# Second layer's messages: edge weight in a float32 one-hot instead of a product split into bf16 parts

## The chip, the cores and the metric

The kernel runs on one core of a Trainium2 chip. The metric is the device time of one execution in microseconds (us); times of several runs are given as their median. A profile is one execution recorded by the hardware profiler. Its engines are PE (TensorE's matmuls; PEld is its weight loads), DVE (VectorE), ACT (ScalarE), POOL (GpSimd) and SP (SyncE).

## The reference, cut to what matters

A graph network of four layers on 3125 nodes with 48 features and 100,000 edges that are sorted by their target node. Each layer normalizes `x`, takes the positive part, computes something along the edges, and adds it to `x`. The change touches the second layer only:

```
h1  = relu(einsum('ni,rij->nrj', h, weight1) + bias1)
h2  = einsum('nrj,rjo->nro', h1, weight2)      # a 48-vector for each node and each of 8 relations
msg = h2[src, edge_type] * edge_weight         # one row gathered for each edge, times a number
agg = segment_sum(msg, dst)                    # summed over the edges of a target node
x   = x + relu(agg + bias2)
```

## The kernel before

The work runs in stages on one core. The first stage builds a count matrix of the graph (`adj`, to about 490 us), the second uses it for layer one (to about 640 us). Then TensorE computes `h2` and SyncE writes it to a table in HBM, `msg_table`, with one row of 48 float32 for each node and relation. The **message stage** of layer two follows, which the change is about, then ten propagations of layer three, then the edge network of layer four, whose gathers (L496) have the same form as those of the message stage.

The message stage goes through the edges in 196 groups of 512. A group is 4 tiles of 128 edges, one edge to a partition. The nodes that a group's edges point at fall into one window of 128 nodes. For each group:

1. ScalarE copies the 4 index columns into a slot of `IDX` (`stage1`, L831 to L833). It waits for `s_seg`, the count of groups that TensorE has finished.
2. GpSimd issues 4 indirect transfers (L484), one for a tile, that bring 128 rows of 48 float32 into slot `k` of `GM`. There are 4 slots, so the gathers of a group wait only for the group four before it. Each transfer raises `s_gath[k]`.
3. VectorE (`message1`, L1120) makes a 128 by 128 one-hot for each tile (L1124: 1 where the edge's target is the node of that column, in bf16), and then waits for the gathers. It multiplies the rows by the edge weights (`norm_c`, L1127) and splits the float32 product into three bf16 parts whose sum is the product: copy, subtract, copy, subtract (L1129 to L1135), with a wait for itself between any two. Then it raises `s_woh`.
4. TensorE (`segments`, L633) waits for `s_woh` and multiplies the 4 one-hots with the 3 parts each: 12 bf16 matmuls into one PSUM bank (L638). It raises `s_seg`.
5. VectorE adds the bank to the window's place in the accumulator `ACC` (`add1`, L1143).

The first 32 groups (`PEEL`) are written out one by one, because TensorE, VectorE and ScalarE build the transposed half of `adj` between them (`transpose_pairs`, `upper_blocks`, `lower_blocks`) and TensorE sums its rows (`degrees`). The other 164 groups are a loop of 41 times 4. Each engine runs its own queue in its written order, and semaphores alone order the engines against each other. When the last group is added, VectorE alone goes on: it joins the accumulator's halves, adds to `x` and normalizes (L1192 to L1218), and then layer three begins on TensorE (L585).

Of the scratch buffer `scr`, `OH1` holds the one-hots of two groups, `GP` the parts of two groups, `WM` and `WMR` the product and its rest.

Of the kernel before, what the change touches and what calls it, by code (L numbers as in the profile page):

```python
# [39 lines left out]
P = 128  # L40
# [71 lines left out]
def gnn(nc, x_d, src_d, dst_d, ea_d, et_d, ew_d, w1_d, w2_d, b1_d, b2_d, lap_d, mf_d,  # L112
        m1_d, mb1_d, m2_d, mb2_d, m3_d, mb3_d, out_d):
    ctx = ExitStack()
    with ctx:
# [3 lines left out]
        def sem(name):  # L119
            return ctx.enter_context(nc.semaphore(name))  # L120
# [96 lines left out]
        IDX = scr[:, 768:784].bitcast(U32).rearrange("p (s c) -> p s c", s=4)  # L217
        OH1 = scr[:, 784:1296].bitcast(BF16).rearrange("p (s t c) -> p s t c", s=2, t=4)
        WM = scr[:, 1296:1488].rearrange("p (t f) -> p t f", t=4)
        GP = scr[:, 1488:2064].bitcast(BF16).rearrange("p (s t j f) -> p s t j f", s=2, t=4, j=3)  # L220
        ACC = scr[:, 2064:2064 + NW * D]
        B2R = scr[:, 4512:4512 + D]
        REL1 = scr[:, 4560:4560 + NC]
        TILE1 = scr[0:1, 5344:5344 + NG].bitcast(I32)
        WMR = scr[:, 5540:5732].rearrange("p (t f) -> p t f", t=4)
        JOIN = scr[:, 0:1200].rearrange("p (q f) -> p q f", f=D)
# [84 lines left out]
        s_shift3 = sem("s_shift3")  # L311
        v_msg = sem("v_msg")
        v_mlp = sem("v_mlp")
# [187 lines left out]
        def _(pe):  # L501
# [130 lines left out]

            def segments(k, g):  # L633
                pe.wait_ge(s_woh, g + (k + 1))
                pe.wait_ge(s_acc, g + (k + 1))
                for t in range(4):
                    for j in range(3):
                        last = nc.tensor.matmul(psum[:, 4 + k % 2, 0:D], lhsT=OH1[:, k % 2, t, :],  # L638
                                                rhs=GP[:, k % 2, t, j, :], start=(t == 0 and j == 0), stop=(t == 3 and j == 2))
                last.then_inc(s_seg, 1)  # L640


            for j in range(PEEL):
                if j < PEEL - 4:
                    for n in range(BEFORE[j], BEFORE[j + 1]):
                        transpose_pairs(1, n, *CH[n])
                else:
                    pe.wait_ge(s_tx, 2 * len(CH))
                    pe.wait_ge(s_ty, 2 * LOWER[-1])
                    degrees((j - PEEL + 4) * NT // 4, (j - PEEL + 5) * NT // 4)  # L650
                if j:
                    segments((j - 1) % 4, (j - 1) // 4 * 4)
            segments(3, PEEL - 4)

# [3 lines left out]
            with pe.Fori(PEEL // 4, NG // 4) as i:  # L658
                for k in range(4):
                    segments(k, pe.snap(i * 4))  # L660
            with pe.If(most > 1):
                with pe.Fori(0, most // 2) as p:
                    with pe.Fori(0, NG // 4) as i:
                        g = pe.snap(p * NG + i * 4 + NG)
                        for k in range(4):
                            segments(k, g)

# [255 lines left out]
        def _(dve):  # L923
# [195 lines left out]

            def message1(k, c, g, m, used):  # L1120

                dve.wait_ge(s_seg, g + (k + 3))
                for t in range(4):
                    vec.tensor_scalar(OH1[:, k % 2, t, :], iota_256[:, 0:P], REL1[:, cut(c + (4 * k + t), 1)], None, ALU.is_equal)  # L1124
                dve.wait_ge(s_gath[k], used)
                parts = GP[:, k % 2, :, :, :]
                vec.tensor_tensor(WM, GM[:, k, :].rearrange("p (t f) -> p t f", t=4), bc(norm_c[:, cut(c + 4 * k, 4)]), ALU.mult).then_inc(v_msg, 1)  # L1127
                dve.wait_ge(v_msg, m + (5 * k + 1))
                vec.tensor_copy(parts[:, :, 0, :], WM).then_inc(v_msg, 1)  # L1129
                dve.wait_ge(v_msg, m + (5 * k + 2))  # L1130
                vec.tensor_tensor(WMR, WM, parts[:, :, 0, :], ALU.subtract).then_inc(v_msg, 1)
                dve.wait_ge(v_msg, m + (5 * k + 3))
                vec.tensor_copy(parts[:, :, 1, :], WMR).then_inc(v_msg, 1)
                dve.wait_ge(v_msg, m + (5 * k + 4))
                vec.tensor_tensor(parts[:, :, 2, :], WMR, parts[:, :, 1, :], ALU.subtract).then_inc(v_msg, 1)  # L1135
                dve.wait_ge(v_msg, m + (5 * k + 5))
                dve.sem_inc(s_woh, 1)  # L1137

# [6 lines left out]
            for j in range(PEEL):  # L1145
                k, g = j % 4, j // 4 * 4
                if j < PEEL - 4:
                    for n in range(BEFORE[j], BEFORE[j + 1]):
                        upper_blocks(1, n, *CH[n])
                message1(k, 4 * g, g, 5 * g, (j // 4 + 1) * 64)  # L1150
                if k == 1:
                    dve.load(base, TILE1[0:1, g:g + 4])
                if j:
                    add1((j - 1) % 4, (j - 1) // 4 * 4)
# [14 lines left out]
            def groups(i, g):  # L1169
                dve.load(base, TILE1[0:1, bass.ds(i * 4, 4)])  # L1170
                m, used = dve.snap(g * 5), dve.snap(g * 16 + 64)
                for k in range(4):
                    message1(k, i * 16, g, m, used)
                    add1(k, g)
# [210 lines left out]
```

## Time and profile before

| | |
|---|---|
| median of 3 runs | 3199.85 us (3198.3 to 3207.13) |
| the profiled execution | 3203.86 us, of which the profile's span is 3202.0 us |
| busy: PE, PEld | 2083.5 us, 1413.3 us |
| busy: DVE | 1962.1 us |
| busy: POOL | 1528.8 us |
| busy: ACT | 874.7 us |
| message stage, first to last gather issue | 716.0 to 1706.8 us |

Busy time is a sum over stages in which other engines set the pace. What counts for the message stage is which engine has no gaps in it.

### The profile page before, as it was taken

What the parts mean: (1) busy time and instruction counts of PE and PEld (TensorE: products, weight loads), DVE (VectorE), ACT (ScalarE), POOL (GpSimd) and SP (SyncE); (2) the same over time, 40 slices, a digit from 0 to 9 for tenths busy, and PEclk for the clock granted to TensorE, in tenths of its full rate; (3) what the DMA queues carried; (4) which work ended last, traced back from release to release, by engine and by line L of the source; (5) the groups of instructions that cost most, each with busy time, mean ns of one, the idle gap of its engine ahead of it and who ended that gap; (6) DMA issues with size and microseconds to landing.
All of it is one profiled execution on the core that took longest, in us unless ns stands there. A gap on an engine that the chain in (4) does not pass through costs nothing.

```text
span 3202.0 us, 70445 instructions
## 1 busy us (share of the span) xinstructions
PE 2083.5 (65%) x19658; PEld 1413.3 (44%) x19709; DVE 1962.1 (61%) x6961; ACT 874.7 (27%) x1954; POOL 1528.8 (48%) x1618
## 2 busy tenths in 40 slices
PE   4888888975511111111113999997888888888887
PEld 2444447954511111111113999995444444444443
DVE  7888887536655554555556666666555555555555
ACT  3777775022200000000000000003444444444443
POOL 4000000007777777777772000004777777777774
PEclk9999998976555555555556999997999999999998
DMA  1000000011111111111110000002333333233332
GB/s 28 0 0 0 0 0 2 3 64 20 21 20 20 19 20 20 20 20 19 20 19 8 2 2 2 2 4 50 52 52 52 52 52 52 52 52 52 52 52 38
DMA packets 201946, 81.66 MB, mean 26 GB/s; under 512 B 147816, under 2 KB 201432, under 8 KB 201824
## 3 DMA queue, kind: packets, MB, share of 16 engines
q0 software_dynamic: 50176, 38.64, 8.4%
q1 hardware_dynamic: 151648, 41.21, 6.3%
q8 instruction: 100, 1.64, 0.2%
q14 instruction: 22, 0.18, 0.0%
HBM read 73.17 MB, written 6.53 MB: 25 GB/s over the span
## 4 chain that ended last, share of the span: by engine, by line
POOL 33%; PE 31%; issue 24%; DVE 5%; ACT 3%; DMA 2%; POOLq 1%; ACTq 0%; DVEq 0%; SPq 0%
POOL scr L484 17%; POOL adj L496 16%; PE psum L590 13%; PE psum L536 6%; PE psum L544 5%; PE psum L585 2%; DMA scr<-msg_table,scr 2%; ACT adj L797 1%; ACT adj L807 1%; PE psum L627 1%; PE psum L618 1%; DVE adj L937 1%; PE psum L567 1%; PE psum L692 0%; PE psum L714 0%
## 5 line engine op out<-in xcount | busy, mean ns | idle before, releaser
L484 POOL DMA_INDIRECT scr<-msg_table,scr x784 | 752.1, 959 | 903.8 <-issue 897.4
L496 POOL DMA_INDIRECT adj<-node_table,adj x784 | 744.5, 950 | 721.6 <-issue 706.0
L638 PE MATMUL psum<-scr 128*128 128x48 bf16 x2352 | 128.2, 214 | 789.1 <-DVEq L1137 789.1
L638 PEld LDWEIGHTS psum<-scr 128*128 128x128 bf16 x2352 | 102.7, 116 | 817.1 <-DVEq L1137 817.1
L590 PE MATMUL psum<-scr,adj 128*128 128x144 bf16 x6600 | 414.5, 226 | 0.0
L590 PEld LDWEIGHTS psum<-scr,adj 128*128 128x128 f16 x6600 | 412.9, 98 | 0.0
L536 PE MATMUL psum<-scr 128*128 128x312 f16 (+1 forms) x1568 | 322.4, 290 | 45.3 <-ACT adj L797 38.2
L797 ACT ACTIVATE adj<-psum 128x312 f32 (+1 forms) x784 | 312.9, 432 | 132.5 <-PE psum L544 132.5
L1002 DVE TENSOR_SCALAR scr<-iota_code,scr 128x600 f16<-128x600 f16 x784 | 259.5, 373 | 49.1 <-PE psum L536 40.5
L833 ACT COPY scr<-idx_msg 128x4 uint32 (+1 forms) x196 | 37.7, 194 | 907.6 <-PE psum L638 905.6
L1303 DVE CAST adj<-psum 128x192 bf16<-128x192 f32 x196 | 70.1, 358 | 300.6 <-PE psum L730 300.6
L544 PE MATMUL psum<-adj,identh 128*128 x784 | 236.1, 301 | 13.2 <-issue 3.9
L714 PE MATMUL psum<-adj 64*128 64x512 f32 x392 | 221.5, 645 | 0.8 <-ACT adj L894 0.8
L1127 DVE TENSOR_TENSOR scr<-scr,norm_c 128x192 f32<-128x192 f32 x196 | 71.6, 365 | 234.5 <-DMA scr<-msg_table,scr 234.5
L724 PE MATMUL psum<-adj 128*128 128x512 f32 x392 | 211.8, 622 | 0.0
L907 ACT ACTIVATE adj<-psum,adj 128x512 f32<-128x512 f32 x196 | 134.7, 687 | 253.3 <-PE psum L724 232.4
L708 PE MATMUL psum<-ident,adj 128*64 128x128 f32 x784 | 118.2, 273 | 121.2 <-DMA adj<-node_table,adj 61.7
L900 ACT ACTIVATE adj<-psum,adj 128x512 f32<-128x512 f32 x196 | 134.8, 688 | 226.2 <-PE psum L717 226.2
L730 PE MATMUL psum<-adj 128*128 128x48 f32 x1568 | 194.1, 267 | 0.8 <-ACT adj L907 0.8
L730 PEld LDWEIGHTS psum<-adj 128*128 128x128 f32 x1568 | 190.6, 192 | 1.8 <-ACT adj L907 1.6
L536 PEld LDWEIGHTS psum<-scr 128*128 128x128 f16 x1568 | 132.4, 97 | 110.7 <-DVE scr L1004 50.9
L1124 DVE TENSOR_SCALAR scr<-iota,scr 128x128 bf16<-128x128 f16 x784 | 146.5, 288 | 33.9 <-issue 33.0
(216 smaller groups left out, 3036.6 us busy)
## 6 DMA issues: line engine op xcount, KB each, us to landing
adj<-rel_rows SPq DMA_DIRECT2D x196, 128.0 KB
scr<-msg_table,scr POOLq DMA_INDIRECT x784, 2.4
adj<-node_table,adj POOLq DMA_INDIRECT x784
adj<-in_edge_attr_dram SPq DMA_DIRECT2D x390, 16.0 KB
msg_table<-scr SPq DMA_DIRECT2D x25, 192.0 KB, 1.8
node_table<-adj SPq DMA_DIRECT2D x1, 600.0 KB, 5.3
x<-in_x_dram SPq DMA_DIRECT2D x1, 576.0 KB
out_dram<-x SPq DMA_DIRECT2D x2, 288.0 KB
```

What stands on the lines that cost most here:

```text
L484: pool.indirect_dma_start(out=GM[:, k, t * D:(t + 1) * D], out_offset=None, in_=msg_table, in_offset=bass.IndirectOffsetOnAxis(ap=IDX[:, k ...
L496: pool.indirect_dma_start(out=G3[:, k, t, 0:D], out_offset=None, in_=node_table, in_offset=bass.IndirectOffsetOnAxis(ap=IDX3[:, k, t:t + 1 ...
L536: last = nc.tensor.matmul(psum[:, 4 + 2 * (k % 2) + h, 0:(q1 - q0) * WIN], lhsT=OHR[:, (2 * k + t) % RING, :], rhs=OHQ[:, (2 * k + t) % RI ...
L544: nc.tensor.matmul(psum[:, 4 + 2 * (k % 2) + h, 0:(q1 - q0) * WIN], lhsT=identh2[:, :], rhs=adj3[:, q0:q1, bass.ds(b, WIN)], start=False, ...
L590: last = nc.tensor.matmul(psum[:, 3 + (b - 1) % 5, (m - m0) * PART:(m - m0 + 1) * PART], lhsT=adj_blk[:, q, m, :], rhs=parts[:, q, :, :], ...
L638: last = nc.tensor.matmul(psum[:, 4 + k % 2, 0:D], lhsT=OH1[:, k % 2, t, :], rhs=GP[:, k % 2, t, j, :], start=(t == 0 and j == 0), stop=(t ...
L714: nc.tensor.matmul(psum[:, k % 2, :], lhsT=W1AC[0:64, :], rhs=GT[0:64, k % 2, :], start=True, stop=False)
L724: nc.tensor.matmul(psum[:, 2 + k % 2, :], lhsT=W2M, rhs=R1[:, k % 2, :], start=True, stop=True).then_inc(s_z2, 1)
L730: last = nc.tensor.matmul(psum[:, 5, t * D:(t + 1) * D], lhsT=R2[:, k % 2, t * P:(t + 1) * P], rhs=W3M, start=True, stop=True)
L797: nc.scalar.activation(adj3[:, q0:q1, bass.ds(b, WIN)], psum[:, 4 + 2 * (k % 2) + h, 0:(q1 - q0) * WIN].rearrange("p (q c) -> p q c", c=WI ...
L1002: vec.tensor_scalar(OHQ[:, (2 * k + t) % RING, :], iota_code[:, :], code_c[:, bass.ds(i * (2 * UNR) + (2 * k + t), 1)], None, ALU.is_equal)
L1124: vec.tensor_scalar(OH1[:, k % 2, t, :], iota_256[:, 0:P], REL1[:, cut(c + (4 * k + t), 1)], None, ALU.is_equal)
```

## The change

`message1` becomes `one_hot1`. The one-hot is float32 now, and the instruction that makes it takes a second operation: compare with the target, then multiply with the edge weight. So the entry of an edge is its weight instead of 1. The product, the four instructions of the split, their waits and their buffers are gone. VectorE no longer waits for the gathers; TensorE does, in `segments`, and multiplies the float32 one-hot with the gathered float32 rows themselves: 4 float32 matmuls for a group. `sem_inc(s_mark, 1)` raises a semaphore that nobody waits for.

```
-        OH1 = scr[:, 784:1296].bitcast(BF16).rearrange("p (s t c) -> p s t c", s=2, t=4)
-        WM = scr[:, 1296:1488].rearrange("p (t f) -> p t f", t=4)
-        GP = scr[:, 1488:2064].bitcast(BF16).rearrange("p (s t j f) -> p s t j f", s=2, t=4, j=3)
+        OH1 = scr[:, 784:1808].rearrange("p (s t c) -> p s t c", s=2, t=4)
...
-        WMR = scr[:, 5540:5732].rearrange("p (t f) -> p t f", t=4)
...
-            def segments(k, g):
+            def segments(k, g, used):
                 pe.wait_ge(s_woh, g + (k + 1))
+                pe.wait_ge(s_gath[k], used)
                 pe.wait_ge(s_acc, g + (k + 1))
+                pe.sem_inc(s_mark, 1)
                 for t in range(4):
-                    for j in range(3):
-                        last = nc.tensor.matmul(psum[:, 4 + k % 2, 0:D], lhsT=OH1[:, k % 2, t, :],
-                                                rhs=GP[:, k % 2, t, j, :], start=(t == 0 and j == 0), stop=(t == 3 and j == 2))
+                    last = nc.tensor.matmul(psum[:, 4 + k % 2, 0:D], lhsT=OH1[:, k % 2, t, :],
+                                            rhs=GM[:, k, t * D:(t + 1) * D], start=(t == 0), stop=(t == 3))
                 last.then_inc(s_seg, 1)
...
-            def message1(k, c, g, m, used):
+            def one_hot1(k, c, g):
 
                 dve.wait_ge(s_seg, g + (k + 3))
                 for t in range(4):
-                    vec.tensor_scalar(OH1[:, k % 2, t, :], iota_256[:, 0:P], REL1[:, cut(c + (4 * k + t), 1)], None, ALU.is_equal)
-                dve.wait_ge(s_gath[k], used)
-                parts = GP[:, k % 2, :, :, :]
-                vec.tensor_tensor(WM, GM[:, k, :].rearrange("p (t f) -> p t f", t=4), bc(norm_c[:, cut(c + 4 * k, 4)]), ALU.mult).then_inc(v_msg, 1)
-                dve.wait_ge(v_msg, m + (5 * k + 1))
-                vec.tensor_copy(parts[:, :, 0, :], WM).then_inc(v_msg, 1)
-                dve.wait_ge(v_msg, m + (5 * k + 2))
-                vec.tensor_tensor(WMR, WM, parts[:, :, 0, :], ALU.subtract).then_inc(v_msg, 1)
-                dve.wait_ge(v_msg, m + (5 * k + 3))
-                vec.tensor_copy(parts[:, :, 1, :], WMR).then_inc(v_msg, 1)
-                dve.wait_ge(v_msg, m + (5 * k + 4))
-                vec.tensor_tensor(parts[:, :, 2, :], WMR, parts[:, :, 1, :], ALU.subtract).then_inc(v_msg, 1)
-                dve.wait_ge(v_msg, m + (5 * k + 5))
-                dve.sem_inc(s_woh, 1)
+                    last = vec.tensor_scalar(OH1[:, k % 2, t, :], iota_256[:, 0:P], REL1[:, cut(c + (4 * k + t), 1)], norm_c[:, cut(c + (4 * k + t), 1)], ALU.is_equal, ALU.mult)
+                last.then_inc(s_woh, 1)
```

## Rows read from the trace of the kernel before

**Rows 1.** The page: busy time, then busy tenths in 40 slices of the span.

```profile
PE 2083.5 (65%) x19658; PEld 1413.3 (44%) x19709; DVE 1962.1 (61%) x6961; ACT 874.7 (27%) x1954; POOL 1528.8 (48%) x1618
...
DVE  7888887536655554555556666666555555555555
...
POOL 4000000007777777777772000004777777777774
```

**Rows 2.** The page: the chain that ended last, as shares of the span.

```profile
POOL 33%; PE 31%; issue 24%; DVE 5%; ACT 3%; DMA 2%; POOLq 1%; ACTq 0%; DVEq 0%; SPq 0%
```

**Rows 3.** Groups of instructions, message stage: count | busy us, mean ns | idle before, releaser.

```profile
L484 POOL DMA_INDIRECT scr<-msg_table,scr x784 | 752.1, 959 | 903.8 <-issue 897.4 <-ACT scr L833 6.4
L1124 DVE TENSOR_SCALAR scr<-iota,scr 128x128 bf16<-128x128 f16 x784 | 146.5, 288 | 33.9 <-issue 33.0
L638 PE MATMUL psum<-scr 128*128 128x48 bf16 x2352 | 128.2, 214 | 789.1 <-DVEq L1137 789.1
L1127 DVE TENSOR_TENSOR scr<-scr,norm_c 128x192 f32<-128x192 f32 x196 | 71.6, 365 | 234.5 <-DMA scr<-msg_table,scr 234.5
L567 PE MATMUL psum<-onesh,adj 128*128 128x1 f16 x625 | 17.3, 165 | 0.6 <-ACT adj L807 0.6
```

**Rows 4.** Timeline of POOL: first and last of 784 gather issues (start, length).

```profile
716.01 1.10 POOL L484 DMA_INDIRECT scr<-msg_table,scr  x1 [665.09 <-issue]
...
1705.82 0.95 POOL L484 DMA_INDIRECT scr<-msg_table,scr  x1 [0.30 <-issue]
```

**Rows 5.** Timeline around two gather issues in the written-out groups.

```profile
732.87 0.36 DVE L1127 TENSOR_TENSOR scr<-scr,norm_c 128x192 f32<-128x192 f32 x1 [1.16 <-DMA scr<-msg_table,scr]
732.97 1.07 POOL L484 DMA_INDIRECT scr<-msg_table,scr  x1 [0.30 <-issue]
...
734.24 0.36 DVE L1135 TENSOR_TENSOR scr<-scr 128x192 bf16<-128x192 f32 x1
734.35 1.07 POOL L484 DMA_INDIRECT scr<-msg_table,scr  x1 [0.30 <-issue]
```

**Rows 6.** Timeline in the loop: a group's last gather, one-hots, product, a copy.

```profile
1005.89 0.95 POOL L484 DMA_INDIRECT scr<-msg_table,scr  x1 [0.30 <-issue]
...
1007.10 0.77 DVE L1124 TENSOR_SCALAR scr<-iota,scr 128x128 bf16<-128x128 f16 x4 [0.78 <-issue]
1007.15 0.95 POOL L484 DMA_INDIRECT scr<-msg_table,scr  x1 [0.30 <-issue]
...
1008.50 0.36 DVE L1127 TENSOR_TENSOR scr<-scr,norm_c 128x192 f32<-128x192 f32 x1 [0.63 <-DMA scr<-msg_table,scr]
...
1009.58 0.26 DVE L1133 CAST scr<-scr 128x192 bf16<-128x192 f32 x1
1009.65 1.00 POOL L484 DMA_INDIRECT scr<-msg_table,scr  x1 [0.30 <-issue]
```

**Rows 7.** Timeline of a gather issue that begins inside a train of one-hots.

```profile
1494.84 0.74 DVE L1124 TENSOR_SCALAR scr<-iota,scr 128x128 bf16<-128x128 f16 x4
1495.25 0.98 POOL L484 DMA_INDIRECT scr<-msg_table,scr  x1 [0.30 <-issue]
```

**Rows 8.** Line L1124: duration ns min/median/max, first and last start.

```profile
L1124 DVE TENSOR_SCALAR scr<-iota,scr x784: 241/254/483, 718.5 to 1706.7; 128x128 bf16<-128x128 f16 x196
```

**Rows 9.** Timeline ahead of the stage: float32 matmuls, 4 to each copy L1107.

```profile
656.76 4.58 PE L627 MATMUL psum<-scr 128*128 128x96 f32 x20
...
658.82 0.56 DVE L1107 COPY scr<-psum 128x384 f32<-128x384 f32 x1 [1.14 <-PE psum L627]
...
660.52 0.56 DVE L1107 COPY scr<-psum 128x384 f32<-128x384 f32 x1 [1.15 <-PE psum L627]
```

**Rows 10.** Float32 matmuls of layer four, 48 columns: the group.

```profile
L730 PE MATMUL psum<-adj 128*128 128x48 f32 x1568 | 194.1, 267 | 0.8 <-ACT adj L907 0.8
```

**Rows 11.** Windows: us, busy by engine (PE first), then the granted clock (0.60, 0.50).

```profile
714.00:880.00 166.00, 90.81 (x1572) 81.97 (x1573) 106.48 (x367) 41.87 (x82) 125.31 (x127) 0.60 0.13 20
...
880.00:1700.00 820.00, 107.98 (x1954) 86.53 (x1951) 415.47 (x1642) 32.65 (x163) 621.52 (x652) 0.50 0.13 20
```

**Rows 12.** Timeline: the last group of the message stage.

```profile
1709.64 0.36 DVE L1127 TENSOR_TENSOR scr<-scr,norm_c 128x192 f32<-128x192 f32 x1 [2.71 <-DMA scr<-msg_table,scr]
...
1711.48 0.66 PE L638 MATMUL psum<-scr 128*128 128x48 bf16 x12 [5.62 <-DVEq L1137]
1712.32 0.20 DVE L1143 TENSOR_TENSOR scr<-scr,psum 128x48 f32 x1 [0.95 <-PE psum L638]
```

More of the change, by code:

```diff
@@ L311, in gnn @@
         s_shift3 = sem("s_shift3")
-        v_msg = sem("v_msg")
         v_mlp = sem("v_mlp")
@@ L651, in _ @@
                 if j:
-                    segments((j - 1) % 4, (j - 1) // 4 * 4)
-            segments(3, PEEL - 4)
+                    segments((j - 1) % 4, (j - 1) // 4 * 4, ((j - 1) // 4 + 1) * 64)
+            segments(3, PEEL - 4, PEEL // 4 * 64)
             pe.wait_ge(s_coef, 1)
@@ L659, in _ @@
                 for k in range(4):
-                    segments(k, pe.snap(i * 4))
+                    segments(k, pe.snap(i * 4), pe.snap(i * 64 + 64))
             with pe.If(most > 1):
@@ L665, in _ @@
                         for k in range(4):
-                            segments(k, g)
+                            segments(k, g, pe.snap(g * 16 + 64))
             with pe.Fori(0, K // 2) as i:
@@ L1149, in _ @@
                         upper_blocks(1, n, *CH[n])
-                message1(k, 4 * g, g, 5 * g, (j // 4 + 1) * 64)
+                one_hot1(k, 4 * g, g)
                 if k == 1:
@@ L1170, in groups @@
                 dve.load(base, TILE1[0:1, bass.ds(i * 4, 4)])
-                m, used = dve.snap(g * 5), dve.snap(g * 16 + 64)
                 for k in range(4):
-                    message1(k, i * 16, g, m, used)
+                    one_hot1(k, i * 16, g)
                     add1(k, g)
```

## The prediction

> **What bounds the kernel now.** I read the page first: by busy time no engine fills the span, and in the message stage (the tenth to twenty-first slice) POOL shows 7 tenths and DVE 4 to 6 [rows 1]. Busy tenths don't say who sets the pace. The chain of waits does better: GpSimd with "issue" (time in which an engine waits for nothing that the profile shows) holds more than half of the span [rows 2]. The groups narrow it to the 784 gather issues, 752.1 us busy, with idle time that is put down to "issue" and almost none to ScalarE's index copies [rows 3]. Then I took POOL's timeline row by row, all 784 of them. Every gap between two gather issues is 0.30 or 0.31 us; no gap holds a wait. The stage is 752.1 us of issues and 783 gaps (238.7 us), together the 990.8 us from the first start at 716.01 to the last end at 1706.77 [rows 3, 4]. So VectorE's product, its split and TensorE's matmuls are all hidden behind GpSimd, and removing their time does nothing by itself. The stage can shrink only if single issues get shorter, or behind the last of them.
>
> Single issues do differ. 636 of the 784 last at most 0.965 us, 0.946 in the mean; 148 are longer, by 10.4 us in all. For each I looked in VectorE's timeline for what ran 0.1 us after the issue began. Under 134 of the 148 it was an instruction that the change removes: L1127 26 times (3.1 us over), L1135 28 times (3.2), L1133 63 times (2.7), L1131 17 times (0.9), sum 9.9 us. Under 12 it was the one-hots (0.34 us together). The excess has a size: at 732.97 an issue begins while the product runs to 733.23, 0.26 us later, and takes 1.07 instead of 0.946 [rows 5]. At 1009.65 the copy runs for another 0.19 us, and the issue takes 1.00 [rows 6]. Each time it is what VectorE has left, less some 0.13 us that an issue can spend before it needs what VectorE holds. An instruction of VectorE that starts after the issue costs it nothing.
>
> **The change, part by part.**
>
> *Product and split gone:* 196 times 5 instructions. Their VectorE time (1.5 us a group) was hidden; their 134 holds go: -9.9 us.
>
> *One-hots in float32 with a second operation:* still 784, still 4 in a row a group. The bf16 form takes 0.254 us alone [rows 8] and 0.74 for four, so one in 0.16. No row shows the new form, so I bound it. From below, it holds nothing: -0.34 us. From above, each group meets as bad a hold as L1135's, 3.2/28 = 0.115 us: 196 x 0.115 = 22.5 us. The nearest row is the present train: 61 of them lie over the start of an issue; most add nothing, as at 1007.15 [rows 6], the worst 0.03 [rows 7], 0.44 us in all counted from 0.945, 0.007 each. The new one also lies at the same place in every group: a group's rows are there 2.6 us after its last gather begins (1005.89 to 1008.50) [rows 6], four float32 matmuls and the add take about 2.1 more (below), so the train starts near 4.8 us, and an issue starts at 5.0, four pitches of 1.25. So I count 196 meetings instead of 61: 1.4 us. With float32 out, an instruction lasts longer (somewhere between 0.16 and the 0.26 of a copy to 192 columns), so I take 2.0 us, that is +1.7 against now.
>
> The Trainium skill, page "SBUF — State Buffer", section "Who interferes with whom", says that VectorE's one-input instructions between SBUF tensors can take both port pairs, and that whoever of VectorE and GpSimd issues first then holds the shared pair for its whole instruction. Copies and one-hots agree with that in kind [rows 6, 7]. The same section has `tensor_tensor` hold up only GpSimd's reads, and infers that descriptor generation is not stalled by it; here it lengthens issues most [rows 5], so the measurement decides.
>
> *Matmuls:* 12 in bf16 (0.66 us a group [rows 12]) become 4 in float32. Each of those makes two records: 200 for the 100 of L627. At the granted clock 0.50 (1.2 GHz) the copies that follow four of them are 1.70 us apart [rows 9]; that they have 96 columns matters little, since 4 with 48 columns take 194.1/196 = 0.99 us at the full clock [rows 10] and the weights are as wide. So +1.04 us a group, 34% of TensorE in the loop where 13% are busy now [rows 11]. It is hidden: a group ends some 4.7 us after its last gather began, and its slot of `GM` is wanted again only when GpSimd has issued three more groups, about 16 us after. The cover is 11 us, and without it each group would pay.
>
> *The wait moved from VectorE to TensorE:* behind it in TensorE's queue stand the transposes of the next written-out group, and behind those the copies of VectorE and ScalarE, with ScalarE's index copies in the same queue. TensorE waited for the same gathers before, through `s_woh`. Its load there goes from 90.81 us in 32 groups [rows 11], 2.8 a group, to 3.9 of 5.2. In the last four written-out groups the 17.3 us of `degrees` come on top [rows 3]: near 6 us a group against 5, a lag of 4 us at most, inside the cover. Cost 0.
>
> *Behind the last gather* nothing hides: rows there at 1709.64, add at 1712.32, 2.68 us [rows 12]. After, from the first float32 matmul to the copy that waits for four, 656.76 to 658.82, 2.06 us [rows 9]: -0.6. At the full clock it would be -1.3.
>
> *Sum:* -9.9 + 1.7 - 0.6 = **-8.8 us**. The profiled execution took 3203.86 us (span 3202.0 and 1.9 around it), so its like should take 3195.1. It lies 4.0 above the median of the runs; from 3199.85 I get **3191.0 us**.
>
> **The rivals.**
>
> *The float32 one-hots hold nothing.* For: a train that begins 0.05 us before an issue adds nothing even now [rows 6]. Against: one that began 0.4 before does [rows 7]. -9.9 - 0.34 - 0.6 = -10.8: 3189.0.
>
> *They eat the gain:* 0.04 to 0.07 us at one issue a group, 8 to 14 us. For: the train sits at the same place each time, and an instruction of 0.2 us and more has room for that. Against: no one-hot row above 0.98. With 10 us: 3199.
>
> *They hold like the split's last instruction* (the other side): at the issue 5.0 us after a group's last gather, 0.115 us in every group, 22.5 us: -10.8 + 22.5 = +11.7, 3211.5. It decides, slower by over 0.3%, from 0.10 us a group. For: a copy between SBUF tensors does hold. Against: the one-hot is such an instruction too and lets the issue in.
>
> The skill's section, taken whole, speaks for this rival, since it gives each holder its full instruction; no run here shows it yet for a float32 one-hot.
>
> *Only copies hold,* and what ran beside the long issues under L1127, L1131 and L1135 was chance: then 2.7 us go, -2.7 + 1.7 - 0.6 = -1.6, 3198.2. Against: 71 long issues under these three. This is what the skill's sentence on `tensor_tensor` would make of it.
>
> **How the numbers follow.** A measurement of this kernel tells about 0.3% (9.6 us) from no change, so faster means below 3190.3. Forecast (holds of 0.3 to 5 us, 3189 to 3194): 0.45, a third of it below that line. No hold: 0.27, nearly all below. Gain eaten: 0.15. Held as by the split: 0.08, all slower. Only copies: 0.05. Faster 0.15 + 0.26 = 0.41, slower 0.08, same 0.51. The range leaves out the slower case and the lowest tail: 3187 to 3202.
>
> **What would show it.** The sum of POOL's 784 issues falls from 752.1 to about 744; gaps stay at 0.30, and no gather waits for ScalarE. The stage from first to last issue is near 982 us. Long issues are left only where a one-hot runs at their start. Float32 matmuls take 1.7 us a group at a granted clock of 0.50, and the add ends the stage some 2.1 us after the last landing. I am wrong if POOL shows a gap above 0.4 us (then the slot's cover was not there), if many issues exceed 1.0 us beside L1124's successor, or if POOL's sum stays at 752 with no product left (then VectorE was not what lengthened it).

## The result, and the profile after

The changed kernel takes 3183.82 us (median of 5 runs, 3176.29 to 3187.28) against 3199.85, a ratio of 0.9941 [0.9928, 0.9955]: faster, by more than the 0.3% that a measurement can tell, and 3.2 us below the low end of the predicted range. The profiled execution took 3182.11 us with a span of 3180.3, 21.7 below the span of before. The medians differ by 16.0, since the profiled execution of before lay 4.0 above its median and the one of after 1.7 below.

The page of the changed kernel: busy time, tenths in 40 slices, the instruction queues, the chain, and the groups that answer to [rows 1 to 3].

```profile
PE 2319.9 (73%) x18874; PEld 1651.4 (52%) x18925; DVE 1731.6 (54%) x5981; ACT 874.2 (27%) x1954; POOL 1515.9 (48%) x1618
...
DVE  7888887434322222222226666676555555555555
...
POOL 4000000007777777777772000005777777777774
...
q8 instruction: 99, 1.62, 0.2%
...
PE 42%; POOL 20%; issue 17%; DMA 12%; ACT 4%; DVE 3%; POOLq 1%; ACTq 0%; DVEq 0%; SPq 0%
...
L480 POOL DMA_INDIRECT scr<-msg_table,scr x784 | 741.7, 946 | 904.5 <-issue 853.9
...
L635 PE MATMUL psum<-scr 128*128 128x48 f32 x1568 | 367.6, 408 | 539.7 <-DMA scr<-msg_table,scr 507.0
L635 PEld LDWEIGHTS psum<-scr 128*128 128x128 f32 x1568 | 342.5, 322 | 565.6 <-issue 565.4
...
L1121 DVE TENSOR_SCALAR scr<-iota,scr,norm_c 128x128 f32<-128x128 f16 x784 | 227.2, 363 | 41.2 <-issue 38.9
```

VectorE fell from 5 or 6 tenths to 2 in the message stage, and POOL still shows 7. The gather issues fell from 752.1 to 741.7 us [rows 3]; one now lasts 946 ns in the mean, which before was the mean of an undisturbed one. TensorE's matmuls of the stage went from 128.2 to 367.6 us, and the stage still didn't grow. The chain's share of PE rose from 31% to 42% and POOL's fell from 33% to 20% [rows 2], but that is only the way the chain takes from end to start, now through the matmuls' rows; the gaps between the gather issues say who paces, and none exceeds 0.31 us.

Timeline of the changed kernel in the message stage, to be held against [rows 4, 6, 7, 12].

```profile
716.77 1.10 POOL L480 DMA_INDIRECT scr<-msg_table,scr  x1 [665.86 <-issue]
...
1200.49 0.20 DVE L1128 TENSOR_TENSOR scr<-scr,psum 128x48 f32 x1 [3.55 <-PE psum L635]
...
1201.63 1.11 DVE L1121 TENSOR_SCALAR scr<-iota,scr,norm_c 128x128 f32<-128x128 f16 x4 [0.93 <-issue]
...
1203.49 1.91 PE L635 MATMUL psum<-scr 128*128 128x48 f32 x8 [3.17 <-DMA scr<-msg_table,scr]
...
1275.73 1.21 DVE L1121 TENSOR_SCALAR scr<-iota,scr,norm_c 128x128 f32<-128x128 f16 x4
1275.90 0.99 POOL L480 DMA_INDIRECT scr<-msg_table,scr  x1 [0.30 <-ACT scr L830]
...
1696.10 0.94 POOL L480 DMA_INDIRECT scr<-msg_table,scr  x1 [0.30 <-issue]
...
1699.94 1.92 PE L635 MATMUL psum<-scr 128*128 128x48 f32 x8 [4.46 <-DMA scr<-msg_table,scr]
1702.03 0.20 DVE L1128 TENSOR_TENSOR scr<-scr,psum 128x48 f32 x1 [4.94 <-PE psum L635]
```

Read it from the top: the stage runs from 716.77 to 1697.04 (the last issue's 1696.10 + 0.94), 980.3 us instead of 990.8. Four float32 one-hots take 1.11 us where four bf16 ones took 0.74, and a group's eight matmul records take 1.91 us. At 1275.90 an issue begins inside a train of one-hots (the four of a group in a row) and takes 0.99; the longest of this kind takes 1.01. Behind the last landing (1699.94) the add comes 2.09 us later; before it was 2.68.

The 21.7 us lie in two places. I cut both spans at the same five events:

| stretch | before | after | difference |
|---|---|---|---|
| start to the first gather issue | 716.01 | 716.77 | +0.8 |
| first gather issue to the end of the last | 990.76 | 980.27 | -10.5 |
| from there to layer three's first matmul (1733.55; 1722.90) | 26.79 | 25.86 | -0.9 |
| layer three, to layer four's first reduction (2160.54; 2137.90) | 426.98 | 415.00 | **-12.0** |
| from there to the end | 1041.46 | 1042.40 | +0.9 |

The larger gain is in layer three, whose code the change doesn't touch. It is a loop on TensorE of five passes, two propagations each, and it differs at the heads of the four passes that follow a branch back to the loop's start. Timeline of TensorE at one head, before the change:

```profile
2073.22 1.30 PE L585 MATMUL psum<-scr,adj 128*128 128x144 bf16 x18 [2.50 <-DVEq L1242]
2076.48 6.04 PE L585 MATMUL psum<-scr,adj 128*128 128x144 bf16 x57 [1.96 <-issue]
```

The same place after the change:

```profile
1972.06 2.05 PE L581 MATMUL psum<-scr,adj 128*128 128x144 bf16 x30 [2.73 <-DVEq L1226]
1974.90 2.99 PE L581 MATMUL psum<-scr,adj 128*128 128x144 bf16 x45 [0.80 <-issue]
```

Before, TensorE stops behind the 18th matmul for 1.96 us, in which it waits for nothing that the profile shows, and then goes on at 0.106 us a matmul. After, it stops behind the 30th for 0.80 us and goes on at 0.066. The windows of the second stretch, before and then after (us, busy PE, PEld, DVE, ACT, POOL, then the granted clock), give the reason for the pace: the clock.

```profile
2076.50:2082.30 5.80, 5.80 (x57) 5.80 (x57) 0.00 (x0) 0.00 (x0) 0.00 (x0) 0.58 0.01 3
```

```profile
1974.90:1977.80 2.90, 2.90 (x47) 2.90 (x48) 0.00 (x0) 0.00 (x0) 0.00 (x0) 1.00 0.03 6
```

Behind the short stop TensorE runs at the upper level, 1.00 (2.4 GHz); behind the long one at 0.58, most of it at the lower level (1.2 GHz). The four heads of before took 9.2 to 9.4 us for these 75 matmuls, the four of after 5.8 to 6.5: 2.9 to 3.5 us each and 12.7 together; the waits ahead of the heads grew by 0.7, which leaves the 12.0. In the head shown it is 3.26 + 6.04 against 2.84 + 2.99, 3.5 us: 1.16 of it the shorter stop, the other 2.3 the clock. Over all four heads the stops make 6.2 us (7.8 before, 1.6 after) and the pace of the matmuls 6.6 (29.4 before, 22.9 after), for the heads of after are not alike. Windows of all four:

```profile
1806.96:1813.46 6.50, 6.50 (x78) 6.50 (x79) 1.43 (x8) 0.00 (x0) 0.00 (x0) 0.74 0.02 5
1889.53:1895.85 6.32, 6.32 (x78) 6.32 (x79) 1.69 (x8) 0.00 (x0) 0.00 (x0) 0.76 0.02 5
1972.06:1977.89 5.83, 5.03 (x78) 4.85 (x79) 1.58 (x8) 0.00 (x0) 0.00 (x0) 1.00 0.02 6
2054.05:2059.88 5.83, 5.04 (x78) 4.85 (x79) 1.62 (x8) 0.00 (x0) 0.00 (x0) 1.00 0.02 6
```

The first two have no stop, but a granted clock of 0.74 and 0.76; the last two have the full clock and a stop of 0.80 us each. The four heads of before had 0.63 or 0.64.

### The profile page after: what moved, and what is told of

Same layout as the page of the kernel before. It is cut to its first block, busy times and chain, and to the rows that moved or that the text cites. A ratio compares the mean times of both kernels' runs of the same rounds, so it can differ in the third digit from the quotient of the medians.

```text
span 3180.3 us, 66872 instructions
## 1 busy us (share of the span) xinstructions
PE 2319.9 (73%) x18874; PEld 1651.4 (52%) x18925; DVE 1731.6 (54%) x5981; ACT 874.2 (27%) x1954; POOL 1515.9 (48%) x1618
## 3 DMA queue, kind: packets, MB, share of 16 engines
q8 instruction: 99, 1.62, 0.2%
## 4 chain that ended last, share of the span: by engine, by line
PE 42%; POOL 20%; issue 17%; DMA 12%; ACT 4%; DVE 3%; POOLq 1%; ACTq 0%; DVEq 0%; SPq 0%
POOL adj L492 16%; PE psum L586 13%; DMA scr<-msg_table,scr 11%; PE psum L635 10%; PE psum L532 6%; PE psum L540 5%; POOL scr L480 4%; PE psum L581 2%; ACT adj L794 1%; ACT adj L804 1%; ACT scr L830 1%; PE psum L623 1%; PE psum L614 1%; PE psum L711 1%; PE psum L563 1%
## 5 line engine op out<-in xcount | busy, mean ns | idle before, releaser
L480 POOL DMA_INDIRECT scr<-msg_table,scr x784 | 741.7, 946 | 904.5 <-issue 853.9
L635 PE MATMUL psum<-scr 128*128 128x48 f32 x1568 | 367.6, 408 | 539.7 <-DMA scr<-msg_table,scr 507.0
L635 PEld LDWEIGHTS psum<-scr 128*128 128x128 f32 x1568 | 342.5, 322 | 565.6 <-issue 565.4
L1128 DVE TENSOR_TENSOR scr<-scr,psum 128x48 f32 x196 | 40.0, 204 | 609.1 <-PE psum L635 608.8
L1121 DVE TENSOR_SCALAR scr<-iota,scr,norm_c 128x128 f32<-128x128 f16 x784 | 227.2, 363 | 41.2 <-issue 38.9
```

Source lines behind the costliest of these rows:

```text
L480: pool.indirect_dma_start(out=GM[:, k, t * D:(t + 1) * D], out_offset=None, in_=msg_table, in_offset=bass.IndirectOffsetOnAxis(ap=IDX[:, k ...
L1121: last = vec.tensor_scalar(OH1[:, k % 2, t, :], iota_256[:, 0:P], REL1[:, cut(c + (4 * k + t), 1)], norm_c[:, cut(c + (4 * k + t), 1)], AL ...
```

## The experiments

### Where the loop lies in TensorE's program

Counted in the compiled programs, TensorE's has 280 instructions fewer after the change, 7 in each of the 40 places where `segments` is written out (the traces agree: 1372 fewer executed, 7 for each of 196 groups), and all stand ahead of layer three's loop. 280 is 256 + 24. A matmul of the loop is two instructions, a load and a multiplication, so 24 instructions are 12 matmuls, the distance from the 18th to the 30th. And the instruction queue of the page brings 1.62 MB in 99 packets, 16.4 KB each (before 1.64 MB in 100). My theory was that the stop falls where such a block of 256 instructions ends, and the rival that the message stage leaves something behind which layer three feels. Instructions that never run move the loop alone: they stand in a branch that this data doesn't take.

The kernel before with 232 more, which by a period of 256 is 24 back, the place of after:

```
             with pe.If(most > 1):
+                for _ in range(232):
+                    pe.sem_inc(s_mark, 1)
                 with pe.Fori(0, most // 2) as p:
```

> The kernel before, with 232 semaphore increments written into the branch of TensorE's program that is skipped in every run (further passes, none here). They are never executed; they only move what follows, layer three's loop, by 232 instructions, so that it lies as in the changed kernel. Theory A (layer three became 12.0 us shorter because its loop lies elsewhere in TensorE's program): first propagation matmul to layer four's first reduction takes 415 us instead of 427, the wait of about 1.95 us behind the 18th matmul at the head of each of the loop's four repeats is gone or under 1 us, the message stage stays at 990.8 us, total 12 us less than before, about 3188. Rival B (layer three is faster because of what TensorE or VectorE did in the message stage): no change, 3200, layer three 427 us.

Measured: 3191.15 us against 3203.37 of the kernel before on that chip, ratio 0.997 [0.9959, 0.9981]. The message stage is 989.75 us, as before; layer three is 415.11. Its TensorE timeline at a head:

```profile
1980.48 2.05 PE L585 MATMUL psum<-scr,adj 128*128 128x144 bf16 x30 [2.61 <-DVEq L1244]
1983.53 2.99 PE L585 MATMUL psum<-scr,adj 128*128 128x144 bf16 x45 [1.01 <-issue]
```

The old message stage with the new place of the loop has the new heads: 30 matmuls, a stop of 1.01 us, 45 at the full clock. As after the change, that holds for the last two heads; the first two have no stop and take 6.1 to 6.5 us. The rival is out.

The changed kernel with 24 more, which puts the loop where it was before:

```
+                for _ in range(24):
+                    pe.sem_inc(s_mark, 1)
```

> The changed kernel with 24 increments in the same skipped branch, so that layer three's loop lies as in the kernel before. Theory A: layer three takes 427 us again, with a wait of about 1.95 us behind the 18th matmul of each repeat; the message stage keeps its 980.3 us; total 12 us more than the changed kernel, about 3192 to 3196, 10 us less than before. Rival B: as the changed kernel, layer three 415 us.

Measured: 3192.07 us, ratio 0.9965 [0.9953, 0.9977]; stage 981.07, layer three 425.13. The stop is behind the 18th matmul again, in all four heads; at 0.8 to 1.5 us it is shorter than the 1.95 that I expected:

```profile
1977.14 1.98 PE L581 MATMUL psum<-scr,adj 128*128 128x144 bf16 x18 [2.81 <-DVEq L1228]
1980.36 5.64 PE L581 MATMUL psum<-scr,adj 128*128 128x144 bf16 x57 [1.25 <-issue]
```

So this run shows the change as I had costed it, with the loop at its old place: -11.3 us between the medians, where I had said -8.8; in the profiled executions layer three is still 1.9 us short of its 426.98. The two runs together, 0.9970 x 0.9965 = 0.9935, make up the whole (0.9941).

Two more places. With 72 more, no block should end soon behind a head; with 48 more, one should end at once:

```
+                for _ in range(72):
+                    pe.sem_inc(s_mark, 1)
```

> The changed kernel with 72 increments in the skipped branch: by the places of the waits seen so far (instruction 222 of a block of 256) the loop's head then has about 246 instructions ahead of the next such place instead of 62. Theory A: no wait inside the head of any repeat, layer three 410 to 413 us, total 2 to 5 us under the changed kernel. Rival B: as the changed kernel.

```
+                for _ in range(48):
+                    pe.sem_inc(s_mark, 1)
```

> The changed kernel with 48 increments in TensorE's skipped branch: the head of layer three's loop then has 14 instructions ahead of the next place 222 of a block of 256, instead of 62. Theory A (the following block arrives some 3.1 us after the head's first matmul, whatever ran before): TensorE waits behind the 6th or 7th matmul of each repeat and goes on some 3.1 us after its first; layer three 427 to 432 us, message stage 980 us. Rival (a shorter head part only moves the wait): 425 us or less, the wait no longer than with 38 instructions.

Measured: 3180.61 us, 0.9933 [0.992, 0.9947], layer three 414.33; and 3197.06 us, 0.9983 [0.9973, 0.9993], layer three 427.41. One head of the first:

```profile
1888.07 4.86 PE L581 MATMUL psum<-scr,adj 128*128 128x144 bf16 x75 [2.37 <-DVEq L1228]
```

And of the second:

```profile
1981.07 0.78 PE L581 MATMUL psum<-scr,adj 128*128 128x144 bf16 x7 [2.62 <-DVEq L1228]
1984.43 6.19 PE L581 MATMUL psum<-scr,adj 128*128 128x144 bf16 x68 [2.59 <-issue]
```

No stop in the first, and a stop behind the 7th matmul, 2.59 us long, in the second. The head shown of the first is its best: the other three have no stop either, but a granted clock of 0.74 to 0.76, and take 6.3 to 6.5 us. So layer three is not at the 410 to 413 us that I expected.

Wherever the stop falls, TensorE goes on about 3 us after the head's first matmul (here 1984.43 - 1981.07 = 3.36; 3.26 before, 2.84 after): what comes late starts to come when the pass begins, and the matmuls that stand ahead of the stop only pass the time. The packets of the instruction queue show what comes. DMA queues in the first head shown above, 2073.22 to 2076.48, before the change, and in the second, 1972.06 to 1974.90, after it:

```profile
q8 instruction: 1, 0.02, 1.8%
```

```profile
q8 instruction: 1, 0.02, 2.1%
```

It is one packet of 16,384 bytes. Before, it comes from 2074.23 to 2075.19, and TensorE goes on at 2076.48; after, from 1972.68 to 1973.62, and TensorE goes on at 1974.90. In every head of these four passes, in all the kernels here, one such packet starts 0.4 to 1.2 us behind the first matmul, and in each of the 31 heads that stop TensorE goes on 1.2 to 1.6 us behind the packet's end. In the two heads of after that don't stop, the packet ended 1.6 and 1.8 us behind the first matmul, and at the lower clock TensorE reached the 31st matmul only 3.3 us behind the first: by then the block was there. In the kernel with 72 more the packet comes just as early, and nothing waits for it.

The price doesn't go by the length of the stop. The kernel with two copies (next section) has stops of up to 1.30 us behind the 30th matmul:

```profile
1979.34 2.05 PE L585 MATMUL psum<-scr,adj 128*128 128x144 bf16 x30 [2.76 <-DVEq L1237]
1982.68 2.99 PE L585 MATMUL psum<-scr,adj 128*128 128x144 bf16 x45 [1.30 <-issue]
```

Its layer three takes 414.8 us all the same, while the kernel with 24 more takes 425.13 with stops of 0.82 to 1.46 behind the 18th. Layer three takes 414 to 416 us in each kernel with no stop or one behind the 30th matmul, and 425 to 427 with one behind the 7th or 18th. The granted clock goes with that: 0.60 to 0.65 over each of these twelve heads, 0.74 to 1.00 over each of the other forty. From after to the long way, 3183.82 to 3180.61, the runs overlap, so I don't call that kernel faster.

### What lengthens a gather issue

The product and the split back in, on other data, beside the new one-hots and matmuls. They read the first four tiles of `x3` in place of the gathered rows and write buffers that nobody reads, behind a wait for the same gathers, so TensorE's work stays as in the changed kernel:

```
                 last.then_inc(s_woh, 1)
+                dve.wait_ge(s_gath[k], used)
+                parts = GP[:, k % 2, :, :, :]
+                vec.tensor_tensor(WM, x3[:, 0:4, :], bc(norm_c[:, cut(c + 4 * k, 4)]), ALU.mult).then_inc(v_msg, 1)
...
+                vec.tensor_copy(parts[:, :, 0, :], WM).then_inc(v_msg, 1)
...
+                vec.tensor_tensor(WMR, WM, parts[:, :, 0, :], ALU.subtract).then_inc(v_msg, 1)
...
+                vec.tensor_copy(parts[:, :, 1, :], WMR).then_inc(v_msg, 1)
...
+                vec.tensor_tensor(parts[:, :, 2, :], WMR, parts[:, :, 1, :], ALU.subtract).then_inc(v_msg, 1)
```

> The changed kernel with VectorE's five instructions of product and split put back behind the same wait for the gathers, on other data (four columns blocks of x) and into buffers that nobody reads; TensorE's program is unchanged. Theory A (these instructions lengthen the gather issues): the 784 issues take 750 to 754 us instead of 741.7, message stage 990 us, layer three 415 us, total 8 to 10 us more than the changed kernel. Rival C (the issues got shorter because of the float32 one-hots, the matmuls or the moved wait): issues 742 us, no change.

Measured: 3217.36 us, 1.005 [1.0031, 1.0068], with 774.6 us of issues where I expected 750 to 754; that is slower than with the real split. Its group of gather issues:

```profile
L484 POOL DMA_INDIRECT scr<-msg_table,scr x784 | 774.6, 988 | 904.5 <-issue 881.6
```

And its timeline in the loop:

```profile
1208.64 0.36 DVE L1129 TENSOR_TENSOR scr<-x,norm_c 128x192 f32<-128x192 f32 x1 [1.42 <-DMA scr<-msg_table,scr]
...
1208.72 1.09 POOL L484 DMA_INDIRECT scr<-msg_table,scr  x1 [0.30 <-issue]
...
1210.02 0.36 DVE L1137 TENSOR_TENSOR scr<-scr 128x192 bf16<-128x192 f32 x1
1210.12 1.08 POOL L484 DMA_INDIRECT scr<-msg_table,scr  x1 [0.30 <-issue]
```

287 issues are long: 114 under the product (16.6 us over 0.946) and 118 under the split's last instruction (14.7). The product starts 0.08 us ahead of an issue here. In the kernel before it started 0.03 to 0.08 behind one 71 times, where it cost nothing. The edge is sharp: all 114 products that lengthened an issue had begun 0.045 us or more ahead of it, and 54 that began 0.044 us or less ahead lengthened none. If that is the reason, the same five instructions a little later should be cheap. A memset of 48 columns ahead of the product delays them by 0.13 us:

```
+                vec.memset(WMR[:, 0, :], 0.0).then_inc(v_msg, 1)
+                dve.wait_ge(v_msg, m + (6 * k + 1))
                 vec.tensor_tensor(WM, x3[:, 0:4, :], bc(norm_c[:, cut(c + 4 * k, 4)]), ALU.mult).then_inc(v_msg, 1)
```

> As the kernel with product and split put back, and one short fill of 48 columns (some 0.1 us) ahead of the product, which delays all five instructions by about 0.13 us. Theory A (a hold needs the instruction to start before the issue does): the product then starts behind the issue instead of 0.07 us ahead of it, and the issues' sum falls from 773 us to between 743 and 755, so that an added instruction makes the kernel 20 to 30 us faster. Rival E (the cost of product and split goes by VectorE's busy time): 773 us or more.

Measured: 3193.23 us, 0.9965 [0.9948, 0.9981]: one instruction more, and 24 us less. 3 issues are long under the product instead of 114; the issues' sum is 751.9. Its timeline in the loop:

```profile
1207.04 0.10 DVE L1129 MEMSET scr<- 128x48 f32 x1 [0.47 <-DMA scr<-msg_table,scr]
1207.05 0.94 POOL L484 DMA_INDIRECT scr<-msg_table,scr  x1 [0.30 <-issue]
...
1207.17 0.36 DVE L1131 TENSOR_TENSOR scr<-x,norm_c 128x192 f32<-128x192 f32 x1
```

The memset starts 0.01 us ahead of the issue with 0.10 us of work, too little for a hold; the product starts 0.12 us behind the issue and holds nothing. That the issue which came first isn't held fits the Trainium skill ("SBUF — State Buffer", section "Who interferes with whom": whoever issues first gets the shared ports). That the product which came second would have to wait doesn't show: it takes 0.36 us as ever. The same section infers that a two-input instruction doesn't stall descriptor generation. Two kernels divide the five instructions to try that; the first keeps the product alone, the second two copies from float32 to bf16:

```
+                vec.tensor_tensor(WM, x3[:, 0:4, :], bc(norm_c[:, cut(c + 4 * k, 4)]), ALU.mult).then_inc(v_msg, 1)
```

> The changed kernel with one instruction a group put back on VectorE behind the wait for the gathers: the product (two inputs in SBUF), on columns of x, into a buffer that nobody reads. Theory A1 (every such instruction between SBUF tensors holds an issue that begins while it runs): long issues where the product started up to 0.2 us before the issue, up to 0.18 us each; sum of the 784 issues 745 to 765 us, by where the landing falls against the next issue. Theory A2 (only copies hold, as the Trainium skill, page SBUF - State Buffer, section Who interferes with whom, infers for descriptor generation): 742 us, no issue lengthened under the product.

```
+                vec.tensor_copy(parts[:, :, 0, :], x3[:, 0:4, :]).then_inc(v_msg, 1)
...
+                vec.tensor_copy(parts[:, :, 1, :], x3[:, 0:4, :]).then_inc(v_msg, 1)
```

> The changed kernel with two copies a group put back (192 columns of x, float32 to bf16, one behind the other, results unread), behind the same wait. Theory A1: long issues where a copy of 0.26 us started 0 to 0.1 us before, at most 0.08 us each; sum of the issues 743 to 757 us. Rival A3 (only two-input instructions hold): 742 us.

Measured: 3201.13 us, 0.9993 [0.998, 1.0005], for the product; 3190.07 us, 0.9958 [0.9946, 0.997], for the copies. Issues with the product alone, in its page and its timeline:

```profile
L484 POOL DMA_INDIRECT scr<-msg_table,scr x784 | 763.8, 974 | 906.1 <-issue 885.4
```

```profile
1204.83 0.36 DVE L1128 TENSOR_TENSOR scr<-x,norm_c 128x192 f32<-128x192 f32 x1 [1.46 <-DMA scr<-msg_table,scr]
...
1204.87 1.13 POOL L484 DMA_INDIRECT scr<-msg_table,scr  x1 [0.30 <-issue]
```

And with the copies:

```profile
L484 POOL DMA_INDIRECT scr<-msg_table,scr x784 | 749.9, 956 | 904.4 <-issue 853.2
```

One two-input instruction of 0.36 us lengthens 130 issues by 17.9 us; two copies of 0.26 us, both of which can meet an issue, lengthen 99 of them under the first by 5.9 us, none beyond 1.06. So both forms hold, and by one measure: an issue is longer by what the instruction had left when the issue began, less 0.13 us (0.128 in the mean under the product, 0.127 under the copy). The product costs more because it lasts longer. Copies that read PSUM instead of SBUF hold nothing: in the changed kernel 25 issues of the written-out groups began under one (`upper_blocks`, up to 0.66 us left), and none is long. For the gather issues of this kernel, then, the Trainium skill's inference would mislead. Whether it is the writing of the descriptors that is held stays open, since a gather issue also reads its index column from `scr`. With 784 issues at 1.25 us, and all of VectorE's instructions tied to the gathers, a shift of 0.1 us decides whether a given instruction meets an issue in every second group or in none.

### Whether TensorE's float32 matmuls have cover

Each group's matmuls twice, the second time over the first's result, so the sums are the same; 128 instructions that never run keep the loop of layer three at the place of after:

```
-                for t in range(4):
+                for t in [0, 1, 2, 3, 0, 1, 2, 3]:
```

> The changed kernel with the four float32 matmuls of each group run twice (the second round starts the sum again, so the result is that of one round), 128 increments in TensorE's skipped branch so that layer three's loop lies as before against the blocks of 256 instructions. Theory A (TensorE is hidden in the message stage, with a cover of some 11 us): issues and gaps unchanged, stage 980 us, and only the tail behind the last gather grows by one round, 1.7 us; no gap above 0.4 us, unless the written-out groups, where TensorE also transposes (near 5.6 us a group then), use the cover up: then up to 15 us there. Rival D (TensorE's longer matmuls already cost time): stage longer by some 1.7 us a group, 300 us.

Measured: 3284.25 us, 1.0252 [1.0229, 1.0274]; the stage 1072.38 us, 92 more than after, though 1.7 us more of TensorE a group should have vanished in a cover of 11; behind the last gather another 11.6 us come on top, where the adds of four groups are still to come. Its group of issues, and its row of waits for ScalarE's index copy (us, times, longest):

```profile
L480 POOL DMA_INDIRECT scr<-msg_table,scr x784 | 740.9, 945 | 996.5 <-issue 930.2
```

```profile
POOL scr L480 <- ACT scr L832: 66.2, 44, 3.5
```

The issues themselves are no longer. 152 gaps between them exceed 0.33 us, up to 3.54; they add 94 us, all of it in the loop. 44 gaps are put down to ScalarE's index copies, which wait for TensorE's `s_seg`. Its timeline in the loop:

```profile
1200.27 0.20 DVE L1130 TENSOR_TENSOR scr<-scr,psum 128x48 f32 x1 [3.94 <-PE psum L635]
1200.45 1.12 DVE L1123 TENSOR_SCALAR scr<-iota,scr,norm_c 128x128 f32<-128x128 f16 x4
...
1201.72 3.62 PE L635 MATMUL psum<-scr 128*128 128x48 f32 x16 [1.63 <-DVE scr L1123]
...
1205.52 0.20 DVE L1130 TENSOR_TENSOR scr<-scr,psum 128x48 f32 x1 [3.94 <-PE psum L635]
```

In the loop VectorE's order is one-hots of a group, then its add (`groups`), so the next group's one-hots start only when TensorE is done with this one, and TensorE waits for them: 3.62 of matmuls, the add, 1.12 of one-hots in a row, 5.25 us a group against GpSimd's 5.0, and more in each fourth group, in which VectorE also loads registers. The new theory: it is this order, not the matmuls. In the written-out groups the add of a group stands behind the one-hots of the next, and there the 92 us have no share. That order in the loop too:

```
+                for k in range(4):
+                    one_hot1(k, i * 16, g)
...
+                    if k:
+                        add1(k - 1, g)
+                    else:
+                        add1(3, before)
+            add1(3, NG - 4)
```

> The kernel with matmuls run twice, and its loop in that same order. Theory F (what made doubled matmuls cost 92 us in the loop was that VectorE makes a group's one-hots only behind the add of the group before, so that TensorE's matmuls, the add and the one-hots follow one another, 5.2 to 6.4 us a group): no gaps above 0.4 us between gathers, stage back to 980 to 985 us, tail about 28 us, total about 3185 to 3190. Rival G (TensorE itself is the bound with doubled matmuls, or the float32 one-hots are too slow): stage still above 1040 us.

Measured: 3187.84 us, 0.995 [0.9932, 0.9969]; 3 gaps above 0.33 us are left of 152, and the stage is 988.39 us. So with that order doubled matmuls cost 8 us and not 92. With the single ones, does the order help? (72 more instructions that never run, as above.)

> The changed kernel with the loop of the message stage in the order that the written-out groups have, one-hots of a group ahead of the add of the group before, and layer three's loop with 246 instructions ahead of the block's end. Theory A (GpSimd alone sets the pace): message stage 979 to 982 us, layer three 414 us, total as the changed kernel with the long runway, about 3180. Rival (VectorE's and TensorE's turn-taking costs something in the changed kernel): stage shorter by more than 2 us.

Measured: 3182.23 us, 0.9941 [0.9927, 0.9955], stage 980.93. It doesn't: the changed kernel's chain of matmuls, add and one-hots is shorter than GpSimd's 5.0 us, and GpSimd paces either way.

## Why the prediction was right and wrong

**GpSimd's issues alone pace the stage, and VectorE lengthens some:** right, and shown from both sides by the product and split put back. The long issues fell from 148 (10.4 us over 0.946) to 40 (1.6 us), 38 of them under one-hots: -8.8 us, for which the steps "-9.9" and "+1.7" gave -8.2. The float32 one-hots hold less than the 2.0 us that I took, 1.43, though they last longer (a median of 344 ns alone, 0.29 in a train) than my upper bound of 0.26; 171 issues met a train, counted as for the 61 of before, where I had put 196, and 38 of them are long. The remaining 1.6 of the issues' 10.4 us is no work of the change: undisturbed issues lasted 0.944 us instead of 0.946, and so they did in the kernel before with its loop moved, while the changed kernel with two copies has 0.946 again.

**Only copies hold, one-hots hold as the split does, gain eaten:** refuted, the first by the product alone (17.9 us), the others by the 1.43 us. That it is so little is in part luck, for it hangs on where the trains fall: with the product alone put back, the same one-hots lengthen 118 issues by 5.3 us.

**Matmuls:** 1.91 us a group instead of 1.70, at the clock I took, 0.50; the loads of the float32 weights alone are 342.5 us in the page, 1.75 a group. Their time is hidden, as I said, but "the cover is 11 us" is wrong as a margin for them. I worked it out for one late group, from the slots of `GM`, and for that it holds: the index copies end 11.5 us in the median ahead of the gathers that read them. A load that comes in every group has only what the loop's serial chain leaves of 5.0 us. In the timeline above the chain is the add at 1200.49, one-hots until 1202.74 and matmuls that could have ended 1.9 later: 0.6 us or so in a group of this kind, more where no register load stands ahead of the one-hots. It happened to be enough.

**The wait moved to TensorE, cost 0:** right, by the gaps. The trace puts 166 of them down to ScalarE's index copies, but they are 0.30 us like the others, and each copy had ended 4.1 us or more before.

**The tail:** -0.6 by 2.06 us behind the landing; 2.09 measured, and -0.9 up to layer three's first matmul.

**The sum is the step that failed.** "-9.9 + 1.7 - 0.6" has terms of the message stage only, and for that stage it holds: with the loop of layer three at its old place the ratio is 0.9965 [0.9953, 0.9977], which from 3199.85 us makes 3188.7 (3184.8 to 3192.5), and I had said 3191.0. It has no term for code behind the stage, which puts that code at no change without a reason. The edit takes 280 instructions out of TensorE's program, and that moved the heads of layer three's passes against the blocks in which its instructions arrive, worth another 12.0 us. The kernel before showed the stop already, 1.9 to 2.0 us in each of four heads with "issue" as its releaser. I didn't look there, since the change doesn't touch these lines.

**What the stop is, and what stays open:** the stop is the wait for the next block of instructions. Shown are its place, which follows the loop's with a period of 256, and its time: it ends 1.2 to 1.6 us behind a packet of the instruction queue, and where TensorE comes late enough there is none. The Trainium skill ("Runtime: NRT & Kernel Launch", section "Instruction fetch mechanics") says that engines take instructions in blocks of 256 and that a branch to a block that isn't held costs a fetch; the 16.4 KB packets and the period agree. It also calls the cost of crossing a block mostly hidden; shortly behind the head of a loop it isn't here (1.9 to 2.0 us in each of the four passes before). Open stays why the clock falls in every head whose stop lies behind the 7th or 18th matmul, and only in some of the others. That clock is half of what the heads gained.

## What to carry to other kernels

An edit that adds or removes instructions moves every loop behind it in its engine's program, so look for stops with "issue" as releaser shortly behind a loop's head, and test placement by itself with instructions in a branch that isn't taken; without that, a 12 us gain here would have been put down to the wrong cause. Where one engine's issues pace a stage, look at what other engines have running at the moment an issue begins: order within 0.1 us decided 24 us. And take the margin for a recurring load from the chain that runs in series in each group, not from the depth of the buffers.

## What the hardware showed that I had not expected

- A loop whose head lies 7 or 18 matmuls ahead of a block's end lost 2.6 to 3.4 us a pass, in the mean, against one with 30. Two fifths to seven tenths of that is the clock (0.60 to 0.65 granted over the head against 0.74 to 1.00), and the length of the stop doesn't decide it: behind stops of 1.28 and 1.30 us after the 30th matmul the next took 0.066 us each, behind one of 0.82 after the 18th 0.096.
- A gather issue that begins under an instruction of VectorE is longer by what that one has left, less 0.13 us: the same for copies, one-hots and two-input instructions between SBUF tensors, and nothing for copies from PSUM. A product held only where it had begun 0.045 us or more ahead.
- An added instruction made a kernel 24 us faster (3217.36 to 3193.23), as it moved a two-input instruction from ahead of the gather issues to behind them.
